# A two-layer convolution block on one core: arguments and output products moved into the next tile's period, channel sums formed in other places

### What does this kernel compute?

```python
gx = x.reshape(bg, cg, h, w)                       # x after the layer's group norm
x_h = gx.mean(axis=3, keepdims=True)               # row sums
x_w = gx.mean(axis=2, keepdims=True)               # column sums
cat = jnp.concatenate([x_h, jnp.transpose(x_w, (0, 1, 3, 2))], axis=2)
hw = jnp.einsum('oc,bcln->boln', w1, cat) + b1[None, :, None, None]
gated = gx * jax.nn.sigmoid(xh_g) * jax.nn.sigmoid(jnp.transpose(xw_g, (0, 1, 3, 2)))
x1 = (gated - mu) / jnp.sqrt(var + EPS) * gn_gamma[None, :, None, None] + gn_beta[None, :, None, None]
dw = lax.conv_general_dilated(gx, w_dw, ...)       # 3x3, one filter a channel
x2 = jnp.einsum('oc,bchw->bohw', w_pw, dw) + b_pw[None, :, None, None]
fm = jnp.abs(jnp.fft.rfft2(gx, norm='ortho')).mean(axis=-1)
fmap = _bilinear_resize(fm, h, w)
weights = wts[:, None] + freq_feat                 # wts from x1, x2 and two softmaxes; freq_feat from fmap
return (gx * jax.nn.sigmoid(weights)).reshape(b, c, h, w)
```

### Which lines change?

- `arguments`, the sigmoids and the products of tile i run in the period of tile i + 1, behind its row transforms, and the scaling with the mean (`add_mean`) goes from ScalarE to VectorE.
- The upsampled map is added in place into `XS`, with a running sum per quarter; the scaling into `X` is in four operations, and the tile's squares are summed by quarters.
- Row sums come from the row transforms' result in eight small matmuls on TensorE; column sums come from one reduction on VectorE over `XS`; GpSimd's chain is left out.
- Row gate and column gate are two products instead of one. The column gate stands ahead of the group sum, the row gate between the arguments. The column product is in four parts between the additions of the next tile.
- The turned tile goes through three pairs of PSUM banks instead of two, and the frequency map is copied by ScalarE.

The core of the diff, by engines:

```diff
@@ GpSimd
-            def front(i, u, first=False):
...
-                for s in range(2):
-                    pool.wait_ge(vector_front.sem, vector_front.at(i, f"add{2 * s + 1}"))
-                    pool.tensor_tensor(TR[:, 1024 * s:1024 * s + 1024].rearrange("p (h w) -> p h w", w=64), rows[:, 0, :, s],
-                                       rows[:, 1, :, s], op=ALU.add).then_inc(pool_front.done(f"half{s}"), 1)
...
-                for k in range(5):
-                    pool.wait_ge(pool_front.sem, pool_front.at(i, f"col{k - 1}" if k else "half1"))
-                    dst = RC[:, 64:128] if n == 64 else TR[:, 0:n]
-                    pool.tensor_tensor(dst, TR[:, 0:n], TR[:, n:2 * n], op=ALU.add).then_inc(pool_front.done(f"col{k}"), 1)
...
@@ ScalarE
-                act.activation(JUNK, X[u], ACT.Square, accum_out=PAR[u][:, 1:2]).then_inc(scalar_front.done("sq"), 1)
-
-            def gate(i, u):
+            def front(i, u, q):
+
+                act.wait_ge(vector_front.sem, vector_front.at(i, f"add{q}"))
+                if begun(i - 2):
...
                     if k == 2 and before is not None:
                         frequencies(before)
+                    if k == 3:
+                        if before is not None:
+                            frequency_map(before)
+                        else:
+                            gate_columns(i, u)
...
             def period(i, u, new=True):
-                gate_stats(i)
-                gate_softmax(i)
+                back = begun(i - 1)
                 for k in range(4):
                     rows_done(i, k)
+                    if k == 0:
+                        gate_softmax(i)
+                    if new:
+                        front(i + 1, 1 - u, k)
+                if back:
+                    sigmoid(i - 1, 0)
+                    sigmoid(i - 1, 1)
+                gate_rows(i, u)
+                if back:
+                    sigmoid(i - 1, 2)
+                    sigmoid(i - 1, 3)
+                nyquist(i)
+                gate_stats(i, new)
+                for k in range(4):
+                    squares(i, k)
                 if new:
-                    front(i + 1, 1 - u)
-                spectrum(i, u, new)
+                    gate_columns(i + 1, 1 - u)
+                root(i, 0)
+                root(i, 1)
                 group_sums(i)
                 if new:
-                    turned(i + 1, i)
+                    turned(i + 1, 1 - u, i)
                 else:
                     frequencies(i)
-                back(i)
-
-            front(0, 0)
-            gate(0, 0)
-            turned(0)
+                    frequency_map(i)
...
@@ VectorE
-                    dve.wait_ge(tensor_front.sem, tensor_front.at(i, f"up{q}"))
-                    s = slice(q * 1024, q * 1024 + 1024)
-                    dve.tensor_tensor(natural_rows(X[u], q), XS[:, s].rearrange("p (h w) -> p h w", w=64),
-                                      pair[0][:, :].rearrange("p (h w) -> p h w", w=64), op=ALU.add).then_inc(vector_front.done(f"add{q}"), 1)
-
-            def sums(i, u):
-                dve.wait_ge(vector_front.sem, vector_front.at(i, "add3"))
-                dve.tensor_reduce(RC[:, 0:64], X[u].rearrange("p (h w) -> p h w", h=64),
-                                  axis=AX.X, op=ALU.add).then_inc(vector_front.done("rows"), 1)
-                dve.wait_ge(vector_front.sem, vector_front.at(i, "rows"))
-                dve.tensor_reduce(PAR[u][:, 0:1], RC[:, 0:64], axis=AX.X, op=ALU.add).then_inc(vector_front.done("total"), 1)
+                dve.wait_ge(tensor_front.sem, tensor_front.at(i, f"up{q}"))
+                s = slice(q * 1024, q * 1024 + 1024)
+                dve.scalar_tensor_tensor(XS[:, s], XS[:, s], 1.0, pair[0][:, :], op0=ALU.mult, op1=ALU.add,
+                                         accum_out=PAR[u][:, 16 + 2 * q:17 + 2 * q]).then_inc(vector_front.done(f"add{q}"), 1)
...
-                dve.tensor_scalar(X[u], X[u], par[:, 6:7], par[:, 7:8], ALU.mult, ALU.add).then_inc(vector_front.done("gx"), 1)
+                for q in (0, 3, 1, 2):
+                    dve.tensor_scalar(natural_rows(X[u], q), XS[:, q * 1024:q * 1024 + 1024].rearrange("p (h w) -> p h w", w=64),
+                                      par[:, 6:7], par[:, 7:8], ALU.mult, ALU.add).then_inc(vector_front.done(f"gx{q}"), 1)
...
+            def raw_columns(i):
+                dve.wait_ge(vector_front.sem, vector_front.at(i, "add3"))
+                dve.tensor_reduce(RC, XS.rearrange("p (h w) -> p w h", w=64), axis=AX.X, op=ALU.add).then_inc(vector_gate.done("csum"), 1)
...
-                dve.tensor_tensor(ggrid, grid, SHW[u][:, 64:128].unsqueeze(1).to_broadcast([P, 64, 64]),
-                                  op=ALU.mult).then_inc(vector_gate.done("t1"), 1)
+                s = slice(16 * q, 16 * q + 16)
+                dve.tensor_tensor(ggrid[:, s], grid[:, s], SHW[u][:, 64:128].unsqueeze(1).to_broadcast([P, 16, 64]),
+                                  op=ALU.mult).then_inc(vector_gate.done(f"t1{q}"), 1)
...
+            def row_sums(i):
+                dve.wait_ge(tensor_gate.sem, tensor_gate.at(i, "rows"))
+                dve.tensor_copy(RS, bank[7][:, 256:320]).then_inc(vector_gate.done("rows"), 1)
...
+            def add_mean(i, u, q):
+                dve.wait_ge(vector_back.sem, vector_back.at(i, f"mul{q}"))
+                r = ARG_ROWS[q]
+                dve.tensor_scalar(SIG[r], SIG[r], 0.5, MEAN, ALU.mult,
+                                  ALU.add).then_inc(vector_out.done(f"mean{q}"), 1)
...
+            def period(i, u, new=True):
+
+                back = begun(i - 1)
+                largest(i)
                 for q in range(4):
-                    dve.wait_ge(scalar_back.sem, scalar_back.at(i, f"sig{q}"))
-
-                    r = ARG_ROWS[q]
-                    dve.scalar_tensor_tensor(SIG[r].rearrange("p (h w) -> p h w", w=64),
-                                             SIG[r].rearrange("p (h w) -> p h w", w=64), PAR[u][:, 9:10], natural_rows(X[u], r),
-                                             op0=ALU.add, op1=ALU.mult).then_inc(vector_back.done(f"mul{q}"), 1)
-
-            def period(i, u, new=True):
-
+                    if new:
+                        add_low(i + 1, 1 - u, q)
+                    gate_columns(i, u, q)
+                row_sums(i)
+                if back:
+                    multiply(i - 1, 1 - u, 0)
+                    multiply(i - 1, 1 - u, 1)
+                gate_rows(i, u)
                 if new:
-                    add_low(i + 1, 1 - u, range(2))
-                weights(i)
-                if new:
-                    add_low(i + 1, 1 - u, range(2, 4))
-                    sums(i + 1, 1 - u)
-                constant(i)
-                weight_map(i)
+                    variance(i + 1, 1 - u)
+                gate_small(i)
+                if back:
+                    multiply(i - 1, 1 - u, 2)
+                    multiply(i - 1, 1 - u, 3)
                 nyquist(i)
                 squares(i, 0)
                 squares(i, 1)
                 if new:
-                    variance(i + 1, 1 - u)
                     normalise(i + 1, 1 - u)
-                    gate_input(i + 1, 1 - u)
                 squares(i, 2)
                 squares(i, 3)
+                weights(i)
+                constant(i)
+                weight_map(i)
                 if new:
-                    filter_mean(i + 1, 1 - u)
+                    raw_columns(i + 1)
+                    column_sums(i + 1, 1 - u)
                 frequency_sum(i, 0)
                 frequency_sum(i, 1)
                 if new:
-                    gate_columns(i + 1, 1 - u)
-                frequency_map(i)
+                    filter_mean(i + 1, 1 - u)
+                if back:
+                    for q in range(4):
+                        add_mean(i - 1, 1 - u, q)
                 if new:
                     logits(i + 1)
...
@@ TensorE
             def up(i, u, q):
-                if q == 0:
-                    if begun(i - 2):
-                        pe.wait_ge(scalar_back.sem, scalar_back.at(i - 2, "sig1"))
-                    if begun(i - 1):
-                        pe.wait_ge(vector_front.sem, vector_front.at(i - 1, "add3"))
-                else:
+                if q > 0:
                     pe.wait_ge(vector_front.sem, vector_front.at(i, f"add{q - 1}"))
...
+            def column_gate(i):
+                pe.wait_ge(vector_gate.sem, vector_gate.at(i, "cols"))
+                mm(bank[7][:, 128:192], w1bd[:, :], CS, start=True, stop=True).then_inc(tensor_gate.done("cols"), 1)
...
+            def row_sums(i):
+                pe.wait_ge(scalar_spectrum.sem, scalar_spectrum.at(i, "b3"))
+                pe.wait_ge(scalar_gate.sem, scalar_gate.at(i, "exprow"))
+                for t in (E_COS, O_COS):
+                    for g in range(NG):
```

(150 more changed lines are left out.)

276 lines of the change are left out of this document (119 added, 157 removed).

### What did one profiled run look like?

How to read it: one execution, slowest core, us unless ns; L and a number is a source line. 1 busy time by engine, 2 the same in 40 slices (tenths; PEclk the granted TensorE clock), 3 DMA queues, 4 the chain that set the end, 5 groups by cost and what they waited for, 6 DMA issues and landing times.

```text
span 9066.0 us, 133747 instructions
## 1 busy us (share of the span) xinstructions
PE 7070.6 (78%) x43910; PEld 5587.3 (62%) x43910; DVE 6304.8 (70%) x8715; ACT 5310.6 (59%) x6631; POOL 1558.1 (17%) x1194
## 2 busy tenths in 40 slices
PE   4777777776888788887888878888788888888887
PEld 3555555534666666666666666666666666666665
DVE  6666666567777777777777777777777777777776
ACT  4333333303666666666666666666666666666666
POOL 0000000012222222222222222222222222222221
PEclk7666666678888888888888888888888888888888
DMA  6333333234222222222222222222222222222222
GB/s 251 148 148 148 148 147 144 79 78 110 94 97 86 88 86 89 102 86 88 86 89 102 86 88 86 88 99 91 88 86 86 97 94 87 88 86 92 98 88 74
DMA packets 557431, 928.79 MB, mean 102 GB/s; under 512 B 423408, under 2 KB 457168, under 8 KB 524624
## 3 DMA queue, kind: packets, MB, share of 16 engines
q1 hardware_dynamic: 557280, 928.24, 28.7%
q0 software_dynamic: 112, 0.05, 0.0%
HBM read 614.67 MB, written 313.52 MB: 102 GB/s over the span
## 4 chain that ended last, share of the span: by engine, by line
issue 39%; PE 26%; POOL 16%; DVE 10%; ACT 3%; DMA 3%; SPq 2%; DVEq 0%; POOLq 0%; ACTq 0%
POOL arena L501 8%; POOL arena L495 7%; PE pair L1382 4%; PE pair L1408 4%; DVE arena L763 3%; PE pair L1489 3%; PE pair L1224 3%; DMA arena<-map_turn 2%; PE pair L1266 2%; PE pair L1270 2%; PE pair L1256 2%; PE pair L1245 1%; SPq L419 1%; PE pair L1229 1%; DVE arena L806 1%
## 5 line engine op out<-in xcount | busy, mean ns | idle before, releaser
L1382 PE MATMUL pair<-turn,arena 128*128 128x164 f32 x8192 | 1385.9, 324 | 297.9 <-ACT arena L618 297.9
L1382 PEld LDWEIGHTS pair<-turn,arena 128*128 128x128 f32 x8192 | 1262.9, 205 | 329.4 <-ACT arena L618 329.4
L1408 PEld LDWEIGHTS pair<-dft_row,arena 128*128 128x128 f32 x8192 | 1213.6, 235 | 204.4 <-ACT arena L681 186.9
L1408 PE MATMUL pair<-dft_row,arena 128*128 128x128 f32 x8192 | 1298.4, 324 | 2.6 <-ACT arena L625 1.5
L1489 PE MATMUL pair<-arena,argw 32*128 32x512 f32 x2048 | 743.3, 1108 | 632.4 <-DMA arena<-map_turn 524.9
L1144 DVE SCALAR_TENSOR_TENSOR arena<-arena 128x1024 f32<-128x1024 f32 x512 | 623.5, 1279 | 712.3 <-ACT arena L681 712.3
L976 DVE TENSOR_TENSOR arena<-arena,pair 128x1024 f32<-128x1024 f32 x512 | 624.2, 1219 | 520.8 <-PE pair L1358 509.6
L1438 PE MATMUL pair<-arena,dft_col 64*128 64x256 f32 (+1 forms) x8192 | 936.7, 378 | 0.0
L491 POOL TENSOR_TENSOR arena<-arena 128x1 f32<-128x1 f32 x127 | 69.6, 548 | 4726.2 <-DVE arena L1086 4726.2
L1489 PEld LDWEIGHTS pair<-arena,argw 32*128 32x128 f32 x2048 | 225.4, 304 | 980.7 <-DMA arena<-map_turn 556.6
L588 ACT ACTIVATE arena<-arena 128x4096 bf16<-128x4096 f32 x128 | 463.2, 3619 | 601.7 <-DVE arena L976 601.7
(11 more groups left out here) (215 smaller groups left out, 12474.5 us busy)
## 6 DMA issues: line engine op xcount, KB each, us to landing
arena<-in_x SPq DMA_DIRECT2D x256, 2048.0 KB, 7.7
out<-arena SPq DMA_DIRECT2D x512, 512.0 KB, 2.6
arena<-low SPq DMA_DIRECT2D x768, 68.0 KB, 2.1
low<-arena SPq DMA_DIRECT2D x96, 256.0 KB, 2.8
map_turn<-arena SPq DMA_DIRECT2D x256, 64.0 KB, 1.6
arena<-map_turn SPq DMA_DIRECT2D x1024, 16.0 KB
arena<-in_w_qkv_t SPq DMA_DIRECT2D x1, 3072.0 KB, 12.3
low<-arena SPq DMA_DIRECT2D x96, 32.0 KB, 2.7
```

Source lines behind the costliest of these rows:

```text
L1382: ins = mm(at_, X[u][:, (c0 + c) * P:(c0 + c + 1) * P], turn[:, :], start=True, stop=True)
L1408: ins = mm(bank[2 + 2 * (k % 2) + c // 4][:, (c % 4) * P:(c % 4 + 1) * P], data, dft_row[:, :], start=True, stop=True)
```

### How fast was the old version?

| | before |
|---|---|
| median of three runs, us | 9064.26 |
| the profiled execution, us | 9067.82 |
| its span, us | 9066.0 |
| TensorE matmul busy, share of the span | 78% |
| TensorE weight loads busy | 62% |
| VectorE busy | 70% |
| ScalarE busy | 59% |
| GpSimd busy | 17% |
| mean granted TensorE clock, share of full speed | 0.808 |

### What did the forecast say?

The prediction took the order of waits, no full engine, to set the period: 41 us to the column gate plus a 15.5 us tail made 56.5 against 54.5, about 250 us over 127 periods, so 9320 us, range 8900 to 9620.

### Did it help?

The kernel now needs 10.5% more time.

The changed kernel takes 10032.71 us, the median of four runs (10013.71 to 10037.1), against 9068.73 us for the kernel before: ratio 1.1055, 95% interval 1.1029 to 1.1081. It is 964 us slower.

The account below looks back on a forecast made before the run.

Parts of the forecast that it names:

- Slower, by a later column gate: Whole kernel: column gate near 41 us instead of 28.6 outweighs the arguments' piece going; slower, chance 0.66.
- three pieces: Tile period of 54.5 us: 28.6 to the gate matmul, 16.4 to ScalarE's last eviction, 9.5 for the arguments.
- the arguments' 9.5 us: Period's third piece, arguments awaiting the map's transfer and passing ScalarE before the next tile; claimed to go.
- 2 us more a period: Each of 127 periods: 56.5 us against 54.5, about 250 us in all.
- The reduction's price: VectorE's raw column sums ahead of the column gate, put at 4.42 us within 23.2 us of VectorE work.
- the first piece: Row transform to column gate: claimed to grow from 28.6 to about 41 us, TensorE idle about 10 us ahead.
- The tail at 15.5 us: Stretch behind the column gate, keeping both square roots, the table load and all evictions; left at about 15.5 us.
- one line of work ahead of the gate: VectorE's additions, products and column sums ahead of the column gate, 23.2 us, plus scaling, squares and small operations, about 9.
- GpSimd's leaving as a gain: VectorE, free of GpSimd, closes gaps; gate at 36 us, period 51.5, time 8680 us; faster had chance 0.3.

### Why was the prediction wrong?

The main cause of the 964 us is the column sum, which became one VectorE reduction of 6.97 us standing alone on the chain of waits: TensorE's queue holds the column gate, which needs it, ahead of the group sum and all turn fills, which do not. With the reduction cut to four of its 64 rows and nothing else changed the kernel took 9165.74 us, 867 less; with the whole reduction and the column gate moved behind the group sum and most of the turn fills it took 9229.37 us, 803 less.

- **Slower, by a later column gate: right.** The prediction had the period as three pieces; the arguments' 9.5 us would go and the column gate come at 41 us after the row transform instead of 28.6. The arguments' piece went to 0.1 us, and the gate came at 44.4; TensorE was idle 12.5 us ahead of it, where the prediction had about 10. It forecast 2 us more a period; in the mean of all periods it was 7.4.
- **The reduction's price: the term that was mis-sized.** The prediction took 4.42 us for the column sums from the row sums of the kernel before, which have as many elements. Read down the columns, 256 bytes from one element to the next, they take 6.97 us; with the same elements read in the order in which they lie the instruction took 4.41 us and the kernel 9584.6 us, inside the range that the prediction gave. This one term, 3.4 us a period with what it adds to the tail, put the time out of it. The other 2 us that the forecast missed a period are the tail (0.9 even without the stride), the rest of the first piece (0.6) and the period before, whose mean is 54.0 us and not the 54.5 of the one that was read. The Trainium skill, "VectorE: DVE Perf Modes", section "Mode 1× (REGULAR) — the baseline", says that odd strides work in this mode. The trace agrees, and it shows a price: 1.70 ns an element against 1.08.
- **The tail at 15.5 us: too short.** It took 17.0 us, against 16.4 before. After 13.1 us with 0.58 us of matmuls, and a granted clock of 0.58 in them, the group sum ran 3.64 us (1.92 before) and the first 24 turn-fill matmuls 4.55 (3.50 before); the granted clock was 0.50 and 0.78 in them, and 1.00 in both before. With the contiguous reduction the wait was shorter and the tail 16.4.
- **Why the gate is late without the reduction: the wrong reason.** The prediction added up VectorE's additions and products as one line of work ahead of the gate. With the four-row reduction, cutting the four output products to a sixteenth left the period at 54.61 us (54.63 with them whole), while leaving 14 of the weight map's 15 shifts out on TensorE brought its mean from 54.6 to 52.0 us. There the arguments, the statistics and the weight map (5.8 us, 3.6 before) on TensorE lead to the column transforms, and these to VectorE's sums and the gate. The sum came near although the output products in it did not set the gate's time.
- **Where the arguments' 9.5 us went.** With the reduction out of the way the gate still comes at 38.0 us, 9.4 later than before, and the mean period is 54.6 us against 54.0. By the order of the lists, the wait ahead of the arguments was traded for their work and VectorE's last steps ahead of the gate; how the 9.4 us divide was not measured beyond the weight map's part.
- **GpSimd's leaving as a gain.** The prediction's case for a faster kernel was that VectorE, free of GpSimd, closes up its gaps and the gate comes at 36 us. Taking GpSimd away did take away its hold on VectorE (an operation on one column took 2.21 us before and takes 0.16 now); but putting its column sums back, beside the output products, still made the changed kernel 451 us faster (9581.59 us). For the kernel the 7 us of reduction were the worse of the two.

### What carries over to other kernels?

An operation moved to another engine must be priced in the access pattern that it will have, and at the place in the queue where its result is waited for. Where a queue runs in order, put a product whose input comes late behind the work that does not need it: the same 7 us of reduction cost 803 us ahead of the turn fills that it does not cost beside them. And when a wait is taken away, look for the chain that is next: here it was as long as the one before.

### What did the runs show of the hardware?

- A float32 reduction of 4096 elements a partition on VectorE took 4.41 us with neighbouring elements and 6.97 us with 256 bytes between them, in each of 128 instances.
- Halving additions on GpSimd beside VectorE products with two inputs in SBUF took 18.2 us instead of about 11, and two such products took 7.65 us instead of 2.48: both sides lose, though not each operation does (a row-gated product of 4096 elements kept its 4.42 us while an addition of 256 elements beside it took 5.02).
- The weight map's matmuls took a mean of 392 ns in the changed kernel and 289 ns before. Ahead of them TensorE had the arguments and the row gate with short waits for ScalarE between; in the period shown the map's 6.1 us have a granted clock of 0.56, near the lower level, and the column transforms behind it 1.00. Before the change the map had 1.00 too. Windows of the map, after and before the change:

```profile
5014.55:5020.66 6.11, 6.11 (x32) 5.99 (x31) 6.00 (x10) 3.45 (x2) 0.55 (x1) 0.56 0.00 0
...
5024.50:5028.00 3.50, 3.50 (x35) 3.50 (x32) 3.26 (x2) 1.89 (x1) 2.00 (x1) 1.00 0.37 70
```
